# A one-column exponential ahead of the first bound, the last tile's transposes moved forward, and V2 of head pair 0 behind the norms

## The chip, the cores and the metric

The kernel runs on the 8 cores of one Trainium2 chip, the same program on each core with its own data. A core has TensorE (PE; its weight loads are shown as PEld), VectorE (DVE), ScalarE (ACT), GpSimd (POOL) and SyncE (SP), and 16 DMA engines. The metric is the device time in microseconds of the slowest core; lower is better. The cores exchange no data.

## The reference

One layer: LayerNorm, then attention and a mixture-of-experts FFN side by side, both added to the input. x is 4 x 4096 x 1024, with 16 heads of 64.

```python
xn = _layernorm(x, axis=-1)
x = x + _L0_attn_ref(xn, ...) + _L0_ffn_ref(xn, ...)
# attention
scores = jnp.einsum('bhqd,bhkd->bhqk', Q, K) / jnp.sqrt(jnp.float32(hd))
attn = jax.nn.softmax(scores, axis=-1)
out = jnp.einsum('bhqk,bhkd->bhqd', attn, V)
out = jax.nn.relu(out @ Wo + bo)          # then normalised over the row
# FFN: each token goes to its argmax expert of 8
inter = inter + mask * jax.nn.gelu(x @ W1[e] + b1[e], approximate=False)
y = inter @ Wo + bo + x                   # then LayerNorm with gamma, beta
```

## The kernel before

Each core has 2048 tokens of its own (half of one sequence of 4096) and needs keys and values of all 4096. The program has four stages, one behind the other: a prologue (to about 129 us), attention (to about 1163 us), the output projection (to about 1227 us), and the FFN.

**Prologue.** Sixteen steps each take a tile of 128 own tokens (float32 path, `xnf`) and one of 128 tokens of the other half (bf16 path, `xnb`). VectorE makes the statistics (L1459 to L1461), ScalarE the square root (L1216) and the normalised own tile `xnf` (L1197). TensorE transposes the own tile into `tp1` (L927) and the other one into `pb` (L937). VectorE copies `tp1` to `xtf` (L1452); ScalarE copies `pb` (L1202) and `xtf` (L1208) to the transposed activations `xnT`. TensorE also makes the router's scores of each own tile (`router`, L901 with the small transpose back at L893, which waits for VectorE's copy `stAB`, L1469).

**Projections of pair 0.** Heads are handled in 8 pairs. For pair 0 the prologue computes, in the order of the list that `groups_first()` returns, Q in 4 pieces of 512 tokens, K in 8, V in 8, and the norms NQ (4) and NK (8), which are column sums of the squares of Q and K (L818). A Q or K piece is 8 matmuls of 512 columns (L804), a V piece 32 of 128 columns (L811), a norm one of 512. All use two PSUM banks `fbAB` in turn: the piece with number f takes bank f % 2, and its first matmul waits until piece f - 2 has been read out. Q and K pieces are read by ScalarE (a square into `sqq`, L1185, and the copy to `QT` or `KT`, L1187), V pieces by VectorE (L1386), norms by a maximum on VectorE (L1394). NK6 names the norm of K piece 6, and so on. From step i = 7 on, TensorE's step i computes two keys of the list, the first ahead of the transposes into `pb`, the second behind them. The keys of the fourth block of the list (Q3, K3, K7, NQ3, NK3, NK7, and V pieces) come after the loop.

**The bound.** In place of a running maximum, the softmax takes an upper bound from the norms: when NK7 has been reduced, VectorE computes it in nine small instructions (`bound(0)`, L1408 to L1422) and releases `s_ng`. The first exponential of ScalarE (L1233) waits for it. ScalarE's program has all 1024 exponentials P of 128 x 1024 in one loop.

**Start of attention.** TensorE issues the scores of exponentials 0 and 1 (two PSUM buffers `sc`, L966), then the last router transpose, then the V pieces that the list has behind NK7, and only then the loop, in which scores n + 2 wait for exponential n. In the loop stand the values (L977), and in between the projections of the next pair (L855, L862), laid out by a table. The projections of pair 0 are all done by then.

Of the kernel before, what the change touches and what calls it, by code (L numbers as in the profile page):

```python
# [11 lines left out]
AF = mybir.ActivationFunctionType  # L12
# [23 lines left out]
def groups_first():  # L36

    out = []
    for k in range(2):
        out.append([("Q", k), ("K", k), ("K", 4 + k), ("V", k), ("NQ", k), ("NK", k),  # L40
                    ("V", 4 + k), ("NK", 4 + k)])
    out.append([("Q", 2), ("K", 2), ("K", 6), ("V", 2), ("NQ", 2), ("NK", 2), ("NK", 6)])
    out.append([("Q", 3), ("K", 3), ("K", 7), ("NQ", 3), ("NK", 3), ("NK", 7), ("V", 3), ("V", 6), ("V", 7)])
    return out


# [24 lines left out]
def index_of(g):  # L71

    seq = [x for blk in groups_first() for x in blk] if g == 0 else groups_fill(g)
    return {key: base_of(g) + i for i, key in enumerate(seq)}
# [34 lines left out]
def build():  # L109
# [42 lines left out]
    with ctx:  # L152
        E = ctx.enter_context

        def sb(stack, name, cols, dt):
            return stack.enter_context(nc.sbuf_tensor(name, [128, cols], dt))
# [6 lines left out]
        idf, w8, bcol = constf[:, 0:128], constf[:, 128:136], constf[:, 136:144]  # L163
# [9 lines left out]
        def part(cols):  # L173
            used[0] += cols
            return tiny[:, used[0] - cols:used[0]]

        epsA = part(1)
# [7 lines left out]
        sdp = [part(2) for j in range(2)]  # L185
# [101 lines left out]
        V = [None, None]  # L287
# [12 lines left out]
        xnf = [sb(st_c, f"xnf{j}", D, F32) for j in range(2)]  # L300
# [22 lines left out]
        def ps(stack, name, cols, dt):  # L323
            return stack.enter_context(nc.psum_tensor(name, [128, cols], dt))
# [9 lines left out]
        tp1 = [ps(pa, f"tp1_{j}", 1024, F32) for j in range(2)]  # L334
# [10 lines left out]
        def sem(name):  # L345
            return E(nc.semaphore(name))
# [9 lines left out]
        s_nm = sem("s_nm")  # L356
        s_np = sem("s_np")
        s_to = sem("s_to")
        s_tp = sem("s_tp")
        s_xf = sem("s_xf")  # L360
# [429 lines left out]
        def _(te):  # L790
# [92 lines left out]

            te.wait_ge(s_cst, 16 * 2)
            first = groups_first()

            def router(t):
# [18 lines left out]
            def project(key):  # L906
                for u in range(n_units(key[0])):
                    unit(key, u)

            for i in range(19):  # L910
                todo = []
                if i >= 7:
                    k, j = divmod(i - 7, 4)
                    todo = first[k][2 * j:2 * j + 2]
                    if j == 0:
                        te.wait_ge(s_w[0], 48)
                        te.wait_ge(s_xo, 4 * k + 4)
                        te.wait_ge(s_xp, 4 * k + 4)
                if 0 <= i - 3 < 16:
                    router(i - 3)  # L920
                t = i - 1
                if 0 <= t < 16:
                    te.wait_ge(s_nm, t + 1)
                    if t >= 2:
                        te.wait_ge(s_xf, t - 1)
                    for kc in range(8):
                        ins = te.transpose(tp1[t % 2][:, kc * 128:(kc + 1) * 128],  # L927
                                           xnf[t % 2][:, kc * 128:(kc + 1) * 128], idf[:, :])
                    ins.then_inc(s_to, 1)
                for key in todo[:1]:  # L930
                    project(key)
                if 0 <= t < 16:
                    te.wait_ge(s_np, t + 1)
                    if t >= 1:
                        te.wait_ge(s_xp, t)
                    for kc in range(8):
                        ins = te.transpose(pb[:, kc * 128:(kc + 1) * 128],  # L937
                                           xnb[t % 2][:, kc * 128:(kc + 1) * 128], idb[:, :])
                    ins.then_inc(s_tp, 1)
                for key in todo[1:]:  # L940
                    project(key)
            te.wait_ge(s_xo, 16)
# [138 lines left out]
            for tt in range(16):  # L1081
# [5 lines left out]
                for g in range(8):  # L1087
                    for hb in range(2):
                        ins = te.matmul(yp[tt % 2][:, hb * 512:(hb + 1) * 512],  # L1089
                                        O_u[:, tt * 1024 + g * 128:tt * 1024 + (g + 1) * 128],  # L1090
                                        wo[:, g * 1024 + hb * 512:g * 1024 + (hb + 1) * 512],
                                        start=(g == 0), stop=(g == 7))
# [9 lines left out]
            with te.If(n > 1):  # L1102
                with te.Fori(1, n) as _p:
                    meet(te)
                    te.wait_ge(f_li, 1)
                    for tt in range(16):
                        ins = te.matmul(zp[0][:, 0:3 * NBLK], oneR2[:, tt * 128:(tt + 1) * 128],
                                        oneB2[:, tt * 3 * NBLK:(tt + 1) * 3 * NBLK],
                                        start=(tt == 0), stop=(tt == 15))
# [53 lines left out]
        def _(se):  # L1163
# [26 lines left out]
            for i in range(20):  # L1190
                t = i - 1
                if 0 <= t < 16:
                    se.wait_ge(s_nr, t + 1)
                    if t >= 2:
                        se.wait_ge(s_to, t - 1)
                        se.wait_ge(s_xns[t % 2], 16 * (t // 2))
                    se.activation(out=xnf[t % 2][:, :], in_=xt[(2 * t) % 6][:, :], func=AF.Identity,  # L1197
                                  bias=nmp[t % 2][:, 0:1], scale=rsp[t % 2][:, 0:1]).then_inc(s_nm, 1)
                t = i - 2
                if 0 <= t < 16:  # L1200
                    se.wait_ge(s_tp, t + 1)
                    se.activation(out=xview[:, :, T + t * 128:T + (t + 1) * 128],  # L1202
                                  in_=pb[:, :].rearrange("p (k r) -> p k r", r=128),
                                  func=AF.Copy).then_inc(s_xp, 1)
                t = i - 3
                if 0 <= t < 16:
                    se.wait_ge(s_xf, t + 1)
                    se.activation(out=xview[:, :, t * 128:(t + 1) * 128],  # L1208
                                  in_=xtf[t % 2][:, :].rearrange("p (k r) -> p k r", r=128),
                                  func=AF.Copy).then_inc(s_xo, 1)  # L1210
                todo = first[(i - 8) // 4][(i % 4) * 2:(i % 4) * 2 + 2] if i >= 8 else []
                for key in todo[:1]:
                    project(key)
                if i < 16:
                    se.wait_ge(s_st, i + 1)
                    se.activation(out=sdp[i % 2][:, :],  # L1216
                                  in_=mvp[i % 2][:, :].rearrange("p (k s) -> p k s", s=2)[:, :, 1],
                                  func=AF.Sqrt, bias=epsA[:, :]).then_inc(s_sq, 1)
                for key in todo[1:]:
                    project(key)  # L1220
            for key in first[3]:
                project(key)


            se.wait_ge(s_np, 16)
            for n in range(1024):
                g = n // 128
# [570 lines left out]
```

## Time and profile before

| | us |
|---|---|
| median of 3 runs | 1741.78 |
| lowest and highest of the 3 | 1740.88, 1773.0 |
| the profiled execution | 1747.21 |
| its span (slowest core, core 3) | 1745.6 |
| spans of its 8 cores | 1728.9 to 1745.6 |

| engine | busy us | share of the span |
|---|---|---|
| PE | 1613.3 | 92% |
| ACT | 1295.5 | 74% |
| PEld | 960.5 | 55% |
| DVE | 813.8 | 47% |
| POOL | 543.1 | 31% |

The times of the trace are microseconds from the span's start on the core named. A busy time is the sum over an engine's instructions; since matmuls are pipelined, the duration of one (0.38 us for 512 columns) is longer than the distance to the next (about 0.22 us), and the distance is what a stream of them costs. The bracket at a row's end is the idle time ahead of it and what ended it.

### The profile page before, as it was taken

What the parts mean: (1) busy time and instruction counts of PE and PEld (TensorE: products, weight loads), DVE (VectorE), ACT (ScalarE), POOL (GpSimd) and SP (SyncE); (2) the same over time, 40 slices, a digit from 0 to 9 for tenths busy, and PEclk for the clock granted to TensorE, in tenths of its full rate; (3) what the DMA queues carried; (4) which work ended last, traced back from release to release, by engine and by line L of the source; (5) the groups of instructions that cost most, each with busy time, mean ns of one, the idle gap of its engine ahead of it and who ended that gap; (6) DMA issues with size and microseconds to landing.
All of it is one profiled execution on the core that took longest, in us unless ns stands there. A gap on an engine that the chain in (4) does not pass through costs nothing.

```text
span 1745.6 us, 43409 instructions; the slowest of 8 cores (1728.9 to 1745.6 us)
## 1 busy us (share of the span) xinstructions
PE 1613.3 (92%) x15960; PEld 960.5 (55%) x15960; DVE 813.8 (47%) x1491; ACT 1295.5 (74%) x1510; POOL 543.1 (31%) x861
## 2 busy tenths in 40 slices
PE   3879999999999999999999998889799999999996
PEld 3655555565565565565555553334566666666662
DVE  6852444553443443343343352247245354546645
ACT  4759999999999999999999999967633323232220
POOL 3222222233332222232222222232244343433320
PEclk8999999999999999999999999999999999999998
DMA  8836546548665455555555558737676566565531
GB/s 240 223 66 98 77 65 98 77 73 114 96 85 90 74 86 83 74 88 81 71 77 76 75 108 161 160 52 276 215 239 210 193 196 216 188 210 181 184 130 47
DMA packets 64609, 224.93 MB, mean 129 GB/s; under 512 B 14800, under 2 KB 17488, under 8 KB 55184
## 3 DMA queue, kind: packets, MB, share of 16 engines
q0 software_dynamic: 53888, 186.05, 52.3%
q1 hardware_dynamic: 9936, 35.72, 6.2%
q8 instruction: 138, 2.26, 0.5%
q14 instruction: 71, 0.58, 0.1%
q10 hardware_dynamic: 576, 0.32, 0.1%
HBM read 284.95 MB, written 96.99 MB: 219 GB/s over the span
## 4 chain that ended last, share of the span: by engine, by line
PE 69%; ACT 16%; issue 6%; DVE 6%; DMA 1%; another core or an unknown queue 1%; ACTq 0%; DVEq 0%; SPq 0%; POOL 0%; POOLq 0%
PE accAB L977 17%; ACT P L1233 15%; PE zp L744 14%; PE yp L757 12%; PE sc L966 10%; PE fbAB L855 8%; PE fbAB L862 4%; PE yp L1089 2%; DVE tiny L1459 1%; DMA xt<-xseq 1%; DVE tiny L1460 1%; PE yp L784 1%; PE fbAB L804 1%; DVE V L1386 1%
## 5 line engine op out<-in xcount | busy, mean ns | idle before, releaser
L1233 ACT ACTIVATE P<-sc,tiny 128x1024 bf16<-128x1024 f32 x1024 | 1031.5, 1216 | 6.7 <-PE sc L966 6.2
L977 PE MATMUL accAB<-P,V 64*128 64x512 bf16 x4096 | 619.2, 376 | 6.3 <-ACT P L1233 2.1
L651 POOL DMA_DIRECT2D w1bf<-w_c x512 | 251.6, 492 | 633.4 <-ACT P L1233 632.0
L966 PE MATMUL sc<-QT,KT 64*128 64x512 bf16 x2048 | 403.3, 378 | 34.8 <-ACT P L1233 28.3
L1138 ACT ACTIVATE hT<-zp,b1s 128x256 bf16<-128x256 f32 (+6 forms) x256 | 117.4, 462 | 238.4 <-PE zp L744 214.3
L744 PE MATMUL zp<-xeT,w1r 128*128 128x256 bf16 (+6 forms) x2048 | 276.2, 280 | 19.4 <-ACT hT L1138 18.5
L977 PEld LDWEIGHTS accAB<-P,V 64*128 64x128 bf16 x4096 | 225.4, 93 | 78.9 <-issue 29.3
L744 PEld LDWEIGHTS zp<-xeT,w1r 128*128 128x128 bf16 x2048 | 199.7, 98 | 105.5 <-issue 24.4
L757 PE MATMUL yp<-wo,hT 128*128 128x512 bf16 x1024 | 257.6, 379 | 0.0
L966 PEld LDWEIGHTS sc<-QT,KT 64*128 64x128 bf16 x2048 | 124.9, 93 | 231.8 <-issue 211.0
L855 PE MATMUL fbAB<-xnT,wqkv 64*128 64x512 bf16 (+1 forms) x1664 | 223.1, 335 | 1.2 <-DVE V L1386 0.9
L600 POOL DMA_INDIRECT w1r<-w1bf,widx x128 | 130.6, 1020 | 282.6 <-PE zp L744 234.5
L862 PEld LDWEIGHTS fbAB<-wqkv,xnT 64*128 64x128 bf16 x3584 | 131.1, 94 | 64.9 <-issue 11.6
L862 PE MATMUL fbAB<-wqkv,xnT 64*128 64x128 bf16 x3584 | 150.7, 216 | 3.8 <-DVE tiny L1394 3.8
L855 PEld LDWEIGHTS fbAB<-xnT,wqkv 64*128 64x128 bf16 x1664 | 92.0, 94 | 90.1 <-issue 14.5
L757 PEld LDWEIGHTS yp<-wo,hT 128*128 128x128 bf16 x1024 | 99.5, 98 | 75.3 <-issue 0.4
L1607 DVE RECIPROCAL rec<-sums 128x128 f32<-128x128 f32 x128 | 121.7, 950 | 9.9 <-DVE rec L1607 0.5
L1596 DVE COPY stAB<-accAB 128x1024 f32<-128x1024 f32 x32 | 39.2, 1224 | 178.4 <-PE accAB L977 178.4
L1386 DVE CAST V<-fbAB 128x1024 bf16<-128x1024 f32 (+1 forms) x36 | 39.8, 1105 | 167.2 <-PE fbAB L862 163.5
L1383 DVE TENSOR_SCALAR KT<-fbAB,small 128x1024 bf16<-128x1024 f32 x28 | 36.0, 1284 | 119.4 <-PE fbAB L855 119.4
L1136 ACT ACTIVATE hT<-zp,b1s 128x100 bf16<-128x100 f32 (+1 forms) x64 | 22.8, 356 | 78.3 <-PE zp L744 57.5
L1337 DVE SCALAR_TENSOR_TENSOR xb<-yp,tiny,xb 128x1024 f32<-128x1024 f32 (+1 forms) x18 | 22.0, 1224 | 100.7 <-PE yp L757 96.9
(174 smaller groups left out, 1186.8 us busy)
## 6 DMA issues: line engine op xcount, KB each, us to landing
w1bf<-w_c POOLq DMA_DIRECT2D x512, 128.0 KB, 3.1
xt<-xseq SPq DMA_DIRECT2D x32, 512.0 KB, 7.7
wo2bf<-wo_c POOLq DMA_DIRECT2D x64, 128.0 KB, 3.0
wo<-wo2bf SPq DMA_DIRECT2D x16, 512.0 KB, 5.1
res_scr<-rt SPq DMA_DIRECT2D x16, 512.0 KB, 4.0
xn_scr<-xnf POOLq DMA_DIRECT2D x16, 256.0 KB, 8.3
wqkv<-wq_c POOLq DMA_DIRECT2D x8, 256.0 KB, 5.7
wqkv<-wk_c POOLq DMA_DIRECT2D x8, 256.0 KB, 7.0
```

The source lines that it names most:

```text
L600: ge.indirect_dma_start(out=w1r[k % 8][:, :], out_offset=None, in_=w1bf[:, :], in_offset=bass.IndirectOffsetOnAxis(widx[:, k:k + 1], 0)).t ...
L651: ge.dma_start(out=w1bf[k * 128 + 32 * j:k * 128 + 32 * (j + 1), :], in_=w1_h[k][32 * j:32 * (j + 1)]).then_inc(s_w1c[k % 4], 16)
L744: ins = te.matmul(zp[z % 2][:, 0:CAPS[e]], w1r[k % 8][:, kc * 256 + (ic % 2) * 128:kc * 256 + (ic % 2 + 1) * 128], xeT[:, lo:lo + CAPS[e]] ...
L757: ins = te.matmul(yp[b % 2][:, hb * 512:(hb + 1) * 512], hT[:, lo:lo + 128], wo2[:, ic * 1024 + hb * 512:ic * 1024 + (hb + 1) * 512], star ...
L855: ins = te.matmul(fb[b][:, lo:hi], w[r0:r1, off:off + 128], xnT[r0:r1, u * S + i * 512 + lo:u * S + i * 512 + hi], start=(phase == 0 and u ...
L862: ins = te.matmul(fb[b][:, j * 128:(j + 1) * 128], xnT[r0:r1, k * S + tok:k * S + tok + 128], w[r0:r1, 2048 + k * 128:2048 + (k + 1) * 128 ...
L966: ins = te.matmul(sc[n % 2][:, h * 512:(h + 1) * 512], KT[g % 2][h * 64:(h + 1) * 64, c * 128:(c + 1) * 128], QT[g % 2][h * 64:(h + 1) * 6 ...
L977: return te.matmul(acc[h][:, :], V[(n // 128) % 2][lo:lo + 64, c * 192 + h * 64:c * 192 + h * 64 + 128], P[n % 7][lo:lo + 64, h * 512:(h + ...
L1138: se.activation(out=hT[:, ic * HR + lo:ic * HR + lo + n], in_=zp[z % 2][:, 0:n], func=AF.Gelu, bias=bias).then_inc(f_G, 1)
L1233: se.activation(out=P[n % 7][:, :], in_=sc[n % 2][:, :], func=AF.Exp, bias=negm[g % 2][:, :], scale=0.125).then_inc(s_P, 1)
L1386: ve.tensor_copy(out=V[g % 2][:, :].rearrange("p (c h d) -> p c h d", h=3, d=64)[:, 4 * i:4 * i + 4 * n, 0:3:2, :], in_=bank.rearrange("p ...
L1607: link(ve.reciprocal(out=rec[:, lo:lo + 128], in_=sums[:, lo:lo + 128]))
```

## The change

Four edits, all in the prologue:

1. `groups_first()`: V2 of pair 0 leaves the third block of the list and stands behind NK7 in the fourth, as the first of now four V pieces there.
2. TensorE: the eight transposes of an own tile become a function `turn(t)`; `turn(15)`, the last, is issued one step earlier, at the end of step 15 between the `pb` transposes and the second key, and not in step 16.
3. ScalarE: the last of the `xtf` to `xnT` copies (tile 15) is issued right behind that of tile 14, in step 17 and not in step 18.
4. ScalarE: an exponential of one column (128 x 1, its result is not used) is issued ahead of the wait for the bound.

```diff
     for k in range(2):
         out.append([("Q", k), ("K", k), ("K", 4 + k), ("V", k), ("NQ", k), ("NK", k),
                     ("V", 4 + k), ("NK", 4 + k)])
-    out.append([("Q", 2), ("K", 2), ("K", 6), ("V", 2), ("NQ", 2), ("NK", 2), ("NK", 6)])
-    out.append([("Q", 3), ("K", 3), ("K", 7), ("NQ", 3), ("NK", 3), ("NK", 7), ("V", 3), ("V", 6), ("V", 7)])
+    out.append([("Q", 2), ("K", 2), ("K", 6), ("NQ", 2), ("NK", 2), ("NK", 6)])
+    out.append([("Q", 3), ("K", 3), ("K", 7), ("NQ", 3), ("NK", 3), ("NK", 7), ("V", 2), ("V", 3), ("V", 6),
+                ("V", 7)])
...
+            def turn(t):
+                if t < 0:
+                    return
+                te.wait_ge(s_nm, t + 1)
+                if t >= 2:
+                    te.wait_ge(s_xf, t - 1)
+                for kc in range(8):
+                    ins = te.transpose(tp1[t % 2][:, kc * 128:(kc + 1) * 128],
+                                       xnf[t % 2][:, kc * 128:(kc + 1) * 128], idf[:, :])
+                ins.then_inc(s_to, 1)
...
-                if 0 <= t < 16:
-                    te.wait_ge(s_nm, t + 1)
-                    if t >= 2:
-                        te.wait_ge(s_xf, t - 1)
-                    for kc in range(8):
-                        ins = te.transpose(tp1[t % 2][:, kc * 128:(kc + 1) * 128],
-                                           xnf[t % 2][:, kc * 128:(kc + 1) * 128], idf[:, :])
-                    ins.then_inc(s_to, 1)
+                if t < 15:
+                    turn(t)
                 for key in todo[:1]:
                     project(key)
...
                     ins.then_inc(s_tp, 1)
+                if t == 14:
+                    turn(15)
                 for key in todo[1:]:
                     project(key)
...
-                t = i - 3
-                if 0 <= t < 16:
+                for t in (14, 15) if i == 17 else (i - 3,) if 3 <= i < 17 else ():
                     se.wait_ge(s_xf, t + 1)
                     se.activation(out=xview[:, :, t * 128:(t + 1) * 128],
                                   in_=xtf[t % 2][:, :].rearrange("p (k r) -> p k r", r=128),
...
+            se.activation(out=sdp[0][:, 0:1], in_=epsA[:, :], func=AF.Exp)
             se.wait_ge(s_np, 16)
```

On TensorE, at the end of the prologue's loop, the order before is this, from the projection Q2 (the first row) over K2, the router of tile 13, the transposes of tile 15 (tp), K6, the transposes into `pb`, V2 (L811), the router of tile 14, and NQ2 and NK2 (L818):

```order
L804 MATMUL fbAB<-xnT,wqkv 128x512 x8
L937 MATMUL pb<-constb,xnb 128x128 x8
L804 MATMUL fbAB<-xnT,wqkv 128x512 x8
L893 MATMUL lgp<-constf,stAB 128x8
L901 MATMUL lgp<-xtf,stAB 32x128 x8
L927 MATMUL tp_1<-constf,xnf 128x128 x8
L804 MATMUL fbAB<-xnT,wqkv 128x512 x8
L937 MATMUL pb<-constb,xnb 128x128 x8
L811 MATMUL fbAB<-wqkv,xnT 128x128 x32
L893 MATMUL lgp<-constf,stAB 128x8
L901 MATMUL lgp<-xtf,stAB 32x128 x8
L818 MATMUL fbAB<-sqq,constb 128x512 x2
```

And of the changed kernel, at the same place from Q2 on:

```order
L805 MATMUL fbAB<-xnT,wqkv 128x512 x8
L943 MATMUL pb<-constb,xnb 128x128 x8
L918 MATMUL tp_1<-constf,xnf 128x128 x8
L805 MATMUL fbAB<-xnT,wqkv 128x512 x8
L894 MATMUL lgp<-constf,stAB 128x8
L902 MATMUL lgp<-xtf,stAB 32x128 x8
L805 MATMUL fbAB<-xnT,wqkv 128x512 x8
L943 MATMUL pb<-constb,xnb 128x128 x8
L819 MATMUL fbAB<-sqq,constb 128x512
L894 MATMUL lgp<-constf,stAB 128x8
L902 MATMUL lgp<-xtf,stAB 32x128 x8
L819 MATMUL fbAB<-sqq,constb 128x512 x2
```

The transposes of tile 15 stand ahead of K2; V2 is gone; NQ2 stands behind the second `pb` transposes, and NK2 and NK6 behind the router of tile 14.

On ScalarE, behind the projections Q2 and K2, the order before was: `pb` of tile 15, `xtf` of tile 14, K6 (square and copy), `xtf` of tile 15, then Q3:

```order
L1202 ACTIVATE xnT<-pb 128x8x128
L1208 ACTIVATE xnT<-xtf 128x8x128
L1185 ACTIVATE sqq<-fbAB,small 128x512
L1187 ACTIVATE KT<-fbAB,small 128x512
L1208 ACTIVATE xnT<-xtf 128x8x128
L1185 ACTIVATE sqq<-fbAB,small 128x512
L1187 ACTIVATE QT<-fbAB,small 128x512
```

And of the changed kernel:

```order
L1210 ACTIVATE xnT<-pb 128x8x128
L1215 ACTIVATE xnT<-xtf 128x8x128 x2
L1193 ACTIVATE sqq<-fbAB,small 128x512
L1195 ACTIVATE KT<-fbAB,small 128x512
L1193 ACTIVATE sqq<-fbAB,small 128x512
L1195 ACTIVATE QT<-fbAB,small 128x512
```

Both copies from `xtf` now stand ahead of the square and the copy of K6.

On TensorE, around the first scores (sc) and the V pieces behind them, before:

```order
L804 MATMUL fbAB<-xnT,wqkv 128x512 x24
L818 MATMUL fbAB<-sqq,constb 128x512 x3
L966 MATMUL sc<-QT,KT 128x512 x4
L893 MATMUL lgp<-constf,stAB 128x8
L811 MATMUL fbAB<-wqkv,xnT 128x128 x96
L966 MATMUL sc<-QT,KT 128x512 x2
```

And of the changed kernel:

```order
L805 MATMUL fbAB<-xnT,wqkv 128x512 x24
L819 MATMUL fbAB<-sqq,constb 128x512 x3
L974 MATMUL sc<-QT,KT 128x512 x4
L894 MATMUL lgp<-constf,stAB 128x8
L812 MATMUL fbAB<-wqkv,xnT 128x128 x128
L974 MATMUL sc<-QT,KT 128x512 x2
```

Between the scores of exponential 1 and those of exponential 2 there are now 128 matmuls of V pieces, where there were 96.

## Rows read from the trace of the kernel before

**Rows 1.** The page: the chain that ended last, by engine.

```profile
PE 69%; ACT 16%; issue 6%; DVE 6%; DMA 1%; another core or an unknown queue 1%; ACTq 0%; DVEq 0%; SPq 0%; POOL 0%; POOLq 0%
```

**Rows 2.** The page: the exponentials, busy, mean ns, idle before them and its releaser.

```profile
L1233 ACT ACTIVATE P<-sc,tiny 128x1024 bf16<-128x1024 f32 x1024 | 1031.5, 1216 | 6.7 <-PE sc L966 6.2
```

**Rows 3.** Timeline of PE on core 3: start, us, instruction, [idle before <- releaser].

```profile
100.25 1.89 PE L804 MATMUL fbAB<-xnT,wqkv 128*128 128x512 bf16 x8
101.97 0.28 PE L893 MATMUL lgp<-constf,stAB 128*128 128x8 f32 x2
...
102.76 1.09 PE L927 MATMUL tp<-constf,xnf 128*128 128x128 f32 x8
103.78 1.89 PE L804 MATMUL fbAB<-xnT,wqkv 128*128 128x512 bf16 x8
105.50 0.61 PE L937 MATMUL pb<-constb,xnb 128*128 128x128 bf16 x8
105.95 1.95 PE L811 MATMUL fbAB<-wqkv,xnT 128*128 128x128 bf16 x32
107.73 0.34 PE L893 MATMUL lgp<-constf,stAB 128*128 128x8 f32 x2
...
109.59 0.78 PE L818 MATMUL fbAB<-sqq,constb 128*128 128x512 bf16 x2 [0.94 <-ACT KT L1187]
...
112.42 0.38 PE L818 MATMUL fbAB<-sqq,constb 128*128 128x512 bf16 x1 [1.35 <-DVE tiny L1394]
112.90 5.34 PE L804 MATMUL fbAB<-xnT,wqkv 128*128 128x512 bf16 x24
...
121.65 7.00 PE L811 MATMUL fbAB<-wqkv,xnT 128*128 128x128 bf16 x96
128.57 0.39 PE L966 MATMUL sc<-QT,KT 64*128 64x512 bf16 x2
```

**Rows 4.** Timeline of ACT on core 3, the same columns.

```profile
99.07 1.24 ACT L1197 ACTIVATE xnf<-xt,tiny 128x1024 f32<-128x1024 f32 x1 [1.60 <-DVE tiny L1444]
...
106.21 1.02 ACT L1202 ACTIVATE xnT<-pb 128x1024 bf16<-128x1024 bf16 x1 [1.42 <-PE pb L937]
107.13 1.05 ACT L1208 ACTIVATE xnT<-xtf 128x1024 bf16<-128x1024 f32 x1
108.08 0.68 ACT L1185 ACTIVATE sqq<-fbAB,small 128x512 bf16<-128x512 f32 x1
108.64 0.69 ACT L1187 ACTIVATE KT<-fbAB,small 128x512 bf16<-128x512 f32 x1
...
123.61 1.28 ACT L1233 ACT_TABLE_LOAD   x1 [3.95 <-DVE tiny L1422]
124.91 2.12 ACT L1233 ACTIVATE P<-sc,tiny 128x1024 bf16<-128x1024 f32 x2
129.07 1.11 ACT L1233 ACTIVATE P<-sc,tiny 128x1024 bf16<-128x1024 f32 x1 [2.04 <-PE sc L966]
```

**Rows 5.** Timeline of DVE on core 3: the casts of V6 and V7.

```profile
126.96 0.69 DVE L1386 CAST V<-fbAB 128x512 bf16<-128x512 f32 x1 [1.09 <-PE fbAB L811]
128.75 0.69 DVE L1386 CAST V<-fbAB 128x512 bf16<-128x512 f32 x1 [1.09 <-PE fbAB L811]
```

**Rows 6.** Busy time by stretch, core 3 (us, x instructions per engine); PEclk third from last.

```profile
122.00:123.00 1.00, 1.00 (x13) 1.00 (x11) 0.63 (x5) 0.00 (x0) 0.00 (x0) 0.50 0.00 0
...
126.00:127.00 1.00, 1.00 (x22) 1.00 (x20) 0.04 (x1) 1.00 (x2) 0.00 (x0) 1.00 0.00 0
```

**Rows 7.** Timeline of core 1, the V pieces on PE.

```profile
121.46 5.52 PE L811 MATMUL fbAB<-wqkv,xnT 128*128 128x128 bf16 x96
```

**Rows 8.** Timeline of core 4, PE: Q3, K3 and K7.

```profile
112.22 6.92 PE L804 MATMUL fbAB<-xnT,wqkv 128*128 128x512 bf16 x24
```

**Rows 9.** The FFN's first matmuls (L744) on core 3: what its idle time waited for.

```profile
  issue: 25.2, 14
```

**Rows 10.** The same on core 2.

```profile
  issue: 20.4, 17
```

## The prediction

> **What bounds the kernel now.** I read the page first. Its chain of work that ended last is 69% PE and 16% ACT [rows 1], which sounds as if TensorE set the whole time. The costliest group says more: the 1024 exponentials are busy for 1031.5 us, and ScalarE was idle ahead of them for 6.7 us in all, 6.2 of it behind TensorE's scores [rows 2]. So through attention ScalarE is full. Whatever delays its unbroken row of exponentials delays attention's end by as much, and the projection and the FFN start behind it. The question for this change is where that unbroken row begins.
>
> The timelines of core 3, the slowest, answer it. ScalarE loads the exponential's table at 123.61, as soon as the bound is there, computes exponentials 0 and 1 from 124.91 on (2.12 us), and then sits idle for 2.04 us until TensorE brings the scores of exponential 2; that one starts at 129.07 [rows 4]. TensorE has these scores late because three V pieces stand ahead of them: 96 matmuls, 121.65 to 128.57, and the scores at 128.57 directly behind [rows 3]. So the row starts at 129.07, and **what ends last ahead of it is the stretch of V pieces on TensorE**, not the bound and not the table. The core shows 2.04 us because its clock was granted at 0.50 in part of that stretch (1.2 GHz) and at 1.00 (2.4 GHz) later [rows 6]. Core 1 had the full clock and did the same 96 matmuls in 5.52 us, where core 3 needed 7.00 [rows 3, 7]. A stretch of 5.52 us from 121.65 would end at 127.17, still behind the end of exponential 1 (124.91 + 2.12 = 127.03 [rows 4]): also at full clock TensorE is the later one, by a little.
>
> **The one-column exponential.** It moves the table load, 1.28 us [rows 4], into the wait of 3.95 us ahead of it [rows 4], and with it exponential 0 starts about 1.3 us earlier relative to the bound. The wait holds the load, and the tiny activation itself, easily. But this only lengthens the idle time ahead of exponential 2. Worth on the path: 0. The cover that hides it is the stretch of V pieces; without it the edit would be worth 1.3.
>
> **V2 behind NK7.** In its new place it adds 32 matmuls ahead of scores 2. The price is read from the pace of the V pieces at full clock: the casts of V6 and V7 start 126.96 and 128.75 [rows 5], so 1.79 us a piece. Its old place agrees: from 105.95 to 107.73, 1.78 us [rows 3]. Cost on the path +1.79. Banks give no wait: V2 takes the bank of NK3, V6 that of V2, with V3's 1.79 us between them for a cast of 0.69 [rows 5].
>
> What does its leaving give back? In its old place V2 was followed by a wait of TensorE: NQ2 and NK2 at 109.59 waited 0.94 us for ScalarE's copy of K6, and NK6 at 112.42 another 1.35 us for VectorE, behind which Q3 starts at 112.90 [rows 3]. K6 itself was done at 105.50 on TensorE, ahead of V2; then ScalarE took the transposed tiles and K6 one after the other without a gap, from 106.21 to 108.64 + 0.69 = 109.33 [rows 4]. So V2 filled time in which TensorE would have waited for K6 anyway. Gain 0; the wait gets longer by what V2 took.
>
> **The transposes of tile 15.** Moved ahead of K2, they need the tile that ScalarE finishes at 99.07 + 1.24 = 100.31 [rows 4]. The signal needs about 0.26 us (109.33 to 109.59 [rows 3, 4]), so they start at 100.57, where K2 started at 100.25 before [rows 3]. They take 1.02 us there as here (102.76 to 103.78 [rows 3]); the order changes, the work does not. Net: K2, K6 and the `pb` transposes end 0.32 us later, and ScalarE takes `pb` at 106.53, not 106.21 [rows 4]. NQ2, behind them, needs only K2's bank and Q2's squares and doesn't wait.
>
> **The last copy from `xtf` ahead of K6.** ScalarE had the two `xnT` copies as one before K6 and one after. One starts 0.95 us before the next instruction (107.13 to 108.08 [rows 4]). Now both are ahead of K6: its copy ends 109.33 + 0.32 + 0.95 = 110.60. NK2 now takes the bank of K6 and waits for exactly this, so it starts at 110.86, where the pair of norms started at 109.59. Tile 15 is done earlier than before, but nobody is waiting for it.
>
> From there the order is as before with one less norm: two norm matmuls (now NK2 and NK6), the router of tile 15, VectorE's copy, then one maximum. Before, NK6 at 112.42 waited for that first maximum, 2.83 us behind 109.59 [rows 3]; now it is Q3 that waits for the first one, since NK2 is reduced first. Q3 starts at 110.86 + 2.83 = 113.69 against 112.90: **+0.79 us**. From Q3 over K3, K7, the last three norms and the scores to the V pieces nothing else changes, so this moves the start of the V pieces by as much, and the bound also.
>
> **Sum.** Front +0.79, V2 +1.79, table 0: exponential 2 at 129.07 + 2.58 = 131.65. Behind it ScalarE is full, so the whole 2.58 arrives at the end. Against the profiled execution 1747.21 + 2.6 = 1749.8; that execution lies 5.4 above the median of the three runs, which are the times to compare: 1741.78 + 2.6 = **1744.4 us**.
>
> Bounds of what the trace doesn't show in its new place: V2 costs 1.79 at full clock, and twice that if it is at 1.2 GHz. The front: at best Q3 comes a whole V piece earlier (-1.78, if the wait for K6 were not there); at worst +0.79 and a stretch at half clock. The tiny exponential lies between 0 and the 3.95 us of its cover, so nothing reaches the path.
>
> **A rule that speaks against the change.** Between the router of tile 14 and NK2 TensorE is now idle from about 107.3 (NQ2 and the router follow the `pb` transposes at once: 105.95 + 0.32 for its start, 0.2 for the norm and 0.79 for the router, as 101.97 to 102.76 [rows 3]) to 110.86, some 3.6 us in one piece, where it had 0.94 and 1.35. Core 4 shows what a lower clock costs behind these waits: Q3, K3 and K7 took 6.92 us there and 5.34 on core 3 [rows 3, 8], a difference of 1.58. The Trainium skill, TensorE: Matmul & The Clock Gate, section "Why this matters for your kernels", warns of exactly such idle gaps between bursts of matmuls, as the array falls back to half rate behind them. By that rule the changed kernel would take 1.6 us more than my sum; the trace agrees in so far as core 4 fell there and core 3 did not, so I keep it as a rival.
>
> **Rivals.**
>
> *The clock falls behind the new gap.* Place: Q3, K3, K7 on the slowest core. Price 1.58 on top: 1741.78 + 2.58 + 1.58 = 1745.9. For it: the gap is longer than any wait there now. Against: only one of the cores that I read lost clock in that stretch, and the sum already holds one such stretch, since core 3 was at half clock in its V pieces. Chance 0.22.
>
> *V2's old place comes free.* If Q3 starts a whole piece earlier, at 111.1, the front gives back what the V stretch costs: -1.78 + 1.79 = 0, so 1741.8. Against it stands K6, which ScalarE can't finish before 109.33, and the copy that is now ahead of it. Chance 0.12.
>
> *The table load counts.* If exponential 2 were late because of exponential 1, not because of TensorE (so if its scores come before 127.03), the earlier start would be worth up to 1.28: +0.79 - 1.28 = -0.5, 1741.3. For it: on a core with full clock the two ends are only 0.14 apart (127.17 and 127.03). Against: V2 pushes them 1.79 apart. Chance 0.06.
>
> *The FFN swallows the shift, and more* (the faster side). The FFN's first matmuls on core 3 sat idle for 25.2 us with no engine named, and 20.4 on core 2 [rows 9, 10]: weights come by gather, and the cores compete for memory. A shifted arrival can meet less of it. Price: the whole difference of 4.8 gone, 2.58 - 4.8 = -2.2, so 1739.6. It decides the sign from the point where those waits fall by more than 2.58. Against: the cores all shift alike, so their meeting doesn't change. Chance 0.10.
>
> **How the numbers follow.** The sum as worked out has 0.50, and the four rivals 0.22, 0.12, 0.06 and 0.10. The range: the likeliest case and the clock's (1744.4 and 1745.9) with V2 itself at half clock (+1.79, 1747.7) and the spread between executions (1747.21 was one, 5.4 above the median) give 1750.5 as the upper end; down to 1740.0 it holds the cases of 1741.8 and 1741.3 and part of the faster one. Every case is within 0.4% of the time before, far inside 2%, which is about what a measurement of this kernel tells from no change; hence faster by over 2% 0.01, slower by over 2% 0.01, the rest 0.98.
>
> **What would show it.** In the profile of the changed kernel: a table load near 120 instead of 123.6, and exponentials 0 and 1 with a longer idle time behind them, 2.04 + 1.28 + 1.79 = 5.1 us on a core like core 3, as the two shifts of 0.79 cancel, and some 3.5 on a core with full clock; 128 V matmuls in a row, 7.3 us at full clock; NK2 waiting about 3.6 us for the copy of K6; the start of Q3 14.6 us behind the start of the last `xnf` tile (113.69 - 99.07), where it was 13.8. I would be wrong in the step of K6 if Q3 starts earlier than before, and in the step of the V stretch if exponential 2 doesn't start 2 to 3 us later. The forecast as a whole is wrong if exponential 2 is late by 2.6 and the end is not: then attention or the FFN has slack that I don't see.

## The result, and the profile after

| | before | changed |
|---|---|---|
| median of 9 runs, us | 1741.78 | 1751.13 |
| ratio | | 1.0041, 95% interval 1.0024 to 1.0058 |
| the profiled execution, us | 1747.21 | 1757.2 |
| start of exponential 2 behind that of the last `xnf` tile, core 3, us | 30.00 | 33.96 |
| the same on all cores, us | 28.24 to 31.58 | 33.96 to 37.77 |

The changed kernel is slower, by 1741.78 x 0.0041 = 7.1 us (4.2 to 10.1). In the median two of the nine runs of the changed kernel count that a disturbance made 127 us longer and more; the ratios, and the median spans of single cores further down, leave such runs out. In a second set of rounds the ratio was 1.0009 (0.9983 to 1.0034). Such intervals are as wide as the effect itself, so the experiments below are read mostly in the trace, by one distance that each of the eight cores of an execution gives: from the start of the last `xnf` tile on ScalarE to the start of exponential 2. Below it is called **the lead-in**. Before, on core 3, it is 129.07 - 99.07 = 30.00 [rows 4].

The timeline of TensorE on core 3 of the changed kernel, over the places of [rows 3]: the moved transposes, NQ2 and the router of tile 14, NK2 and NK6, Q3 with K3 and K7, the V pieces, scores 2.

```profile
100.24 1.06 PE L918 MATMUL tp<-constf,xnf 128*128 128x128 f32 x8 [0.15 <-issue]
...
105.84 0.38 PE L819 MATMUL fbAB<-sqq,constb 128*128 128x512 bf16 x1
...
106.27 0.65 PE L902 MATMUL lgp<-xtf,stAB 128*32 128x128 f32 x16
110.42 1.01 PE L819 MATMUL fbAB<-sqq,constb 128*128 128x512 bf16 x2 [3.51 <-ACT KT L1195]
...
111.59 1.08 PE L902 MATMUL lgp<-xtf,stAB 128*32 128x128 f32 x16
113.91 7.93 PE L805 MATMUL fbAB<-xnT,wqkv 128*128 128x512 bf16 x24 [1.24 <-DVE tiny L1402]
...
124.98 7.31 PE L812 MATMUL fbAB<-wqkv,xnT 128*128 128x128 bf16 x128
132.22 0.39 PE L974 MATMUL sc<-QT,KT 64*128 64x512 bf16 x2
```

The wait for the copy of K6 is there with 3.51 us. Behind it the 24 matmuls of Q3, K3 and K7 take 7.93 us, where they took 5.34 [rows 3], and the router ahead of them 1.08 and not 0.65. The V stretch has its 128 matmuls in 7.31.

Busy time by stretch on the same core, with the granted clock (PEclk) as the third number from the end, in stretches of 2 us around that wait:

```profile
106.00:108.00 2.00, 0.91 (x20) 0.60 (x18) 0.88 (x2) 1.90 (x3) 0.00 (x0) 1.00 0.99 170
108.00:110.00 2.00, 0.00 (x0) 0.00 (x0) 0.01 (x1) 2.00 (x4) 0.00 (x0) 0.74 0.35 64
110.00:112.00 2.00, 1.57 (x12) 1.27 (x16) 0.00 (x0) 0.17 (x1) 0.00 (x0) 0.50 0.00 0
...
118.00:120.00 2.00, 2.00 (x8) 0.78 (x7) 0.00 (x0) 0.90 (x2) 0.00 (x0) 0.70 0.00 0
```

The clock falls from 1.00 to 0.50 (2.4 to 1.2 GHz) within the wait, in which TensorE did nothing, and comes back only when most of Q3, K3 and K7 is through.

ScalarE on core 3, against [rows 4]: the last `xnf`, the two copies from `xtf`, the copy of K6, the table load with the one-column exponential, exponentials 0 and 1, exponential 2.

```profile
98.75 1.24 ACT L1205 ACTIVATE xnf<-xt,tiny 128x1024 f32<-128x1024 f32 x1 [0.90 <-DVE tiny L1452]
...
107.02 1.99 ACT L1215 ACTIVATE xnT<-xtf 128x1024 bf16<-128x1024 f32 x2
...
109.48 0.69 ACT L1195 ACTIVATE KT<-fbAB,small 128x512 bf16<-128x512 f32 x1
...
123.28 1.28 ACT L1232 ACT_TABLE_LOAD   x1
124.57 0.20 ACT L1232 ACTIVATE tiny<-tiny 128x1 f32<-128x1 f32 x1
127.23 2.12 ACT L1241 ACTIVATE P<-sc,tiny 128x1024 bf16<-128x1024 f32 x2 [2.46 <-DVE tiny L1430]
132.71 1.11 ACT L1241 ACTIVATE P<-sc,tiny 128x1024 bf16<-128x1024 f32 x1 [3.36 <-PE sc L974]
```

The table load now lies in the wait for the bound, and the bound is still waited for 2.46 us behind it; exponential 2 waits for the scores for 3.36. The lead-in is 132.71 - 98.75 = 33.96.

On the page, of core 6, the chain and the row of the exponentials, against [rows 1, 2]:

```profile
PE 75%; ACT 14%; issue 5%; DVE 4%; DMA 1%; ACTq 0%; DVEq 0%; SPq 0%; POOL 0%; POOLq 0%
...
L1241 ACT ACTIVATE P<-sc,tiny 128x1024 bf16<-128x1024 f32 x1024 | 1038.4, 1205 | 20.0 <-PE sc L974 13.7
```

Cores 6 and 7 of this one execution are a case of their own, from the stretch 130 to 230 us of core 6:

```profile
130.00:230.00 100.00, 99.42 (x927) 54.89 (x927) 28.66 (x38) 87.46 (x81) 24.11 (x49) 0.81 0.50 68
```

The granted clock was 0.81 on the mean of that stretch, where core 3 had 1.00. There ScalarE was no longer full, and the last exponential came 1046.6 us behind exponential 2. On the other six cores it came 1032.0 to 1032.5 behind, as before (1032.1 to 1032.6). The second execution of the changed kernel had it at 1032.0 to 1033.6 on all cores. So these 14 us are not told of as the change's effect. The lower clock was there in the prologue already: from 100 to 135 us it was 0.72 on core 6 and 0.75 on core 7, against 0.85 on the other six, and these two have the longest lead-ins, 37.77 and 36.46.

### The profile page after: what moved, and what is told of

The parts are those of the page before. It is cut to its first block, busy times and chain, and to the rows that moved or that the text cites. A ratio compares the mean times of both kernels' runs of the same rounds, so it can differ in the third digit from the quotient of the medians.

```text
span 1755.6 us, 43411 instructions; the slowest of 8 cores (1739.8 to 1755.6 us)
## 1 busy us (share of the span) xinstructions
PE 1642.7 (94%) x15960; PEld 972.7 (55%) x15960; DVE 814.6 (46%) x1491; ACT 1303.5 (74%) x1511; POOL 545.7 (31%) x861
## 4 chain that ended last, share of the span: by engine, by line
PE 75%; ACT 14%; issue 5%; DVE 4%; DMA 1%; ACTq 0%; DVEq 0%; SPq 0%; POOL 0%; POOLq 0%
PE accAB L985 18%; PE zp L745 14%; ACT P L1241 13%; PE yp L758 13%; PE sc L974 11%; PE fbAB L856 8%; PE fbAB L863 4%; PE yp L1097 3%; PE fbAB L805 1%; PE fbAB L812 1%; DMA xt<-xseq 1%; PE yp L785 1%; DVE tiny L1467 1%; DVE tiny L1468 1%; DVE V L1394 1%
## 5 line engine op out<-in xcount | busy, mean ns | idle before, releaser
L985 PE MATMUL accAB<-P,V 64*128 64x512 bf16 x4096 | 628.5, 381 | 5.9 <-ACT P L1241 2.1
L974 PE MATMUL sc<-QT,KT 64*128 64x512 bf16 x2048 | 408.8, 383 | 33.6 <-ACT P L1241 28.0
L856 PE MATMUL fbAB<-xnT,wqkv 64*128 64x512 bf16 (+1 forms) x1664 | 228.2, 342 | 1.3 <-DVE V L1394 0.9
L1388 DVE TENSOR_SCALAR QT<-fbAB,small 128x1024 bf16<-128x1024 f32 x14 | 18.0, 1284 | 93.3 <-PE fbAB L856 93.3
```

What stands on the lines that cost most here:

```text
L856: ins = te.matmul(fb[b][:, lo:hi], w[r0:r1, off:off + 128], xnT[r0:r1, u * S + i * 512 + lo:u * S + i * 512 + hi], start=(phase == 0 and u ...
L974: ins = te.matmul(sc[n % 2][:, h * 512:(h + 1) * 512], KT[g % 2][h * 64:(h + 1) * 64, c * 128:(c + 1) * 128], QT[g % 2][h * 64:(h + 1) * 6 ...
L985: return te.matmul(acc[h][:, :], V[(n // 128) % 2][lo:lo + 64, c * 192 + h * 64:c * 192 + h * 64 + 128], P[n % 7][lo:lo + 64, h * 512:(h + ...
```

## The experiments

Two theories stood against each other. Both have the V2 piece in the path with 1.8 us. A: the rest of the loss is TensorE's clock, which falls behind the long wait that V2 leaves ahead of NK2. B: the rest comes from the moved work itself, whatever the clock. The lead-ins, in us, with the wait ahead of NK2 (for `v2_stays`, ahead of NQ2) and the number of the 8 cores on which Q3, K3 and K7 took more than the 5.34 us of the full clock:

| kernel | wait ahead of the norms | cores of 8 with over 5.34 us | lead-in, mean of 8 | lowest and highest |
|---|---|---|---|---|
| before | 0.94 | 1 | 29.15 | 28.24, 31.58 |
| changed | 3.51 | 8 | 35.08 | 33.96, 37.77 |
| `after_again`, the same | 3.5 | 8 | 33.65 | 32.74, 34.69 |
| `v2_only` | 2.56 | 8 | 31.94 | 31.75, 32.15 |
| `copy_back` | 2.56 | 8 | 32.53 | 31.85, 33.74 |
| `v2_stays` | 1.88 | 8 | 31.51 | 30.46, 32.57 |
| `v2_twice` | 1.62 | 5 | 31.62 | 30.44, 33.93 |
| `v2_fill` | none | 0 | 30.50 | 30.42, 30.56 |
| `exp_only` | 0.94 | 2 | 28.88 | 28.24, 31.65 |
| `k6_first` | 0.97 | 5 | 30.32 | 28.24, 31.71 |
| `v3_gap` | 0.94 | 3 | 27.53 | 26.96, 28.67 |
| `v3_k6` | 0.97 | 0 | 26.97 | 26.96, 26.99 |
| `v3_k6_again` | 0.97 | 2 | 27.40 | 26.96, 28.68 |

Without cores 6 and 7 the mean of the changed kernel's first execution is 34.40. The V pieces behind have a clock of their own, which the third column doesn't hold: before, they took 7.00 to 7.02 us and not 5.52 on cores 3, 4 and 5. The profiled executions of `copy_back` and `v2_twice` took 1765.83 and 1767.06 us; that was lost on cores 4 and 5 behind attention (590 to 601 us from the last exponential to the end, 567 to 575 on the other six).

**Edit 1 alone (`v2_only`).** The kernel before with the new list:

```diff
-    out.append([("Q", 2), ("K", 2), ("K", 6), ("V", 2), ("NQ", 2), ("NK", 2), ("NK", 6)])
+    out.append([("Q", 2), ("K", 2), ("K", 6), ("NQ", 2), ("NK", 2), ("NK", 6)])
```

and V2 ahead of V3 in the next one.

> Only edit 1: V2 behind NK7, the transposes, the copy and the table load as in the kernel before. Measure: start of exponential 2 behind the start of the last xnf tile on the same core; before 28.2 to 28.4 us with the full clock, 30.0 with half clock in the V pieces, after 34.0 to 34.7 on six cores. Theory A (TensorE's clock falls behind the one long wait that V2 leaves): K6 is copied as early as before, so NK2 starts 10.5 behind xnf, the wait ahead of it is 2.6, Q3 starts at 13.35 (13.83 before); with a lower clock on part of the cores 31 to 33. Theory B (the clock has nothing to do with the gap, only the added work counts): 28.3 - 0.5 + 1.8 = 29.6 on every core. Time: A +2 to +4 us, B +1.3 us against the kernel before.

Lead-in 31.75 to 32.15; Q3 started 13.06 behind `xnf` on two cores and up to 14.01 on the others, and the 24 matmuls took 6.86 to 8.20 on all of them. A, and on every core rather than on a part. On core 3:

```profile
112.78 8.07 PE L805 MATMUL fbAB<-xnT,wqkv 128*128 128x512 bf16 x24 [1.24 <-DVE tiny L1395]
```

This Q3, at 112.78, is 0.77 us nearer to `xnf` than before (13.06 against 13.83), so V2's leaving does give something back at the front. The ratio, 0.9996 (0.9949 to 1.0043), doesn't resolve it.

**Edits 2, 3 and 4 alone (`v2_stays`).** The changed kernel with the old list.

> Edits 2, 3 and 4 without edit 1: V2 keeps its old place, the rest as in the changed kernel. The copy of K6 is late by 0.32 + 0.95, so Q3 starts 13.83 + 1.27 = 15.1 behind xnf. V2 fills the gap, TensorE waits about 2.0 us in one piece. Theory A (clock falls behind the long gap): the clock holds, Q3, K3, K7 take 5.34 us, exponential 2 at 28.3 + 1.3 = 29.6 on most cores; time +1.3 us against before. Theory B (what is lost beyond the added work comes from the later copy of K6 and the moved transposes themselves): Q3, K3, K7 take 7 to 8 us here too, exponential 2 at 31.5 to 33.

On this A failed as I had put it. The wait was 1.88 us and V2 was in its place, yet all eight cores lost clock. The timeline of TensorE, core 3:

```profile
110.94 0.61 PE L818 MATMUL fbAB<-sqq,constb 128*128 128x512 bf16 x2 [1.88 <-ACT KT L1194]
...
113.60 0.38 PE L818 MATMUL fbAB<-sqq,constb 128*128 128x512 bf16 x1 [1.35 <-DVE tiny L1401]
114.08 6.90 PE L804 MATMUL fbAB<-xnT,wqkv 128*128 128x512 bf16 x24
```

Two waits, 1.88 and 1.35, cost the clock here, where 0.94 and 1.35 [rows 3] had cost it on one core. It isn't one long gap that is needed. B's numbers aren't met either: the 24 matmuls took 6.45 to 6.91 us and not 7 to 8, and four of the eight lead-ins lie below its 31.5. Q3 started at 14.82 on seven cores and not at 15.1. Ratio 1.0033 (0.9979 to 1.0087).

Taken apart, then, edit 1 alone lengthens the mean lead-in by 2.8 us and the other three by 2.4. V2 is about half of the loss.

**Edit 3 undone (`copy_back`).** In the changed kernel:

```diff
-                for t in (14, 15) if i == 17 else (i - 3,) if 3 <= i < 17 else ():
+                for t in (i - 3,) if 3 <= i < 19 else ():
```

> The changed kernel with edit 3 undone: the last xtf copy again behind K6. K6 is copied 0.95 earlier, so Q3 starts 13.7 behind xnf where the changed kernel has 14.9 to 15.2; the wait ahead of NK2 is 2.6 us and not 3.5. Theory A (clock): the shorter wait lets the clock fall on fewer cores or for less; exponential 2 between 29.9 (no core falls) and 32.5. Theory B: exactly 0.95 us less than the changed kernel, 33.0 to 33.8 on every core.

The wait was 2.56, 0.95 less; the mean lead-in fell by 1.1 against the second execution of the changed kernel and by 2.5 against the first (1.9 without its cores 6 and 7). So the shorter wait is there, and the clock was lost on all cores still. B's bounds (33.0 to 33.8) are missed by six cores, A's upper one by two. Ratio 1.0046 (0.9986 to 1.0106).

**The wait filled by half (`v2_twice`) and in full (`v2_fill`).** In the changed kernel, ahead of the keys of step 17; `v2_fill` goes over the four j twice:

```diff
+                if i == 17:
+                    for j in range(4):
+                        for kc in range(8):
+                            tok = (8 + j) * 128
+                            te.matmul(tp1[0][:, j * 128:(j + 1) * 128],
+                                      xnT[:, kc * S + tok:kc * S + tok + 128],
+                                      wqkv[0][:, 2048 + kc * 128:2048 + (kc + 1) * 128],
+                                      start=(kc == 0), stop=(kc == 7))
```

> The changed kernel, and 32 extra matmuls with V2's operands into a free PSUM tile, ahead of NK2 where TensorE waits; their result is not used. The real V2 stays behind NK7. Nothing else moves: K6 is copied as late as in the changed kernel. The wait is 1.75 us and not 3.5. Theory A (the clock falls behind the idle gap): Q3 at 14.6 behind xnf, Q3, K3, K7 in 5.34 us at full clock, exponential 2 at 28.3 + 2.58 = 30.9, 3 to 4 us earlier than in the changed kernel though TensorE does more; time +2.6 us against before. Theory B (the extra comes from elsewhere): as the changed kernel, 34.0 to 34.7.

> As v2_twice, with the extra matmuls twice, 64 in all, so that the wait ahead of NK2 is filled (3.5 - 3.56 = none left); their result is not used. The wait of 1.24 us ahead of Q3 stays. Theory A (the clock falls behind the idle gap and the longer it is the surer): Q3 at 14.2 to 14.4 behind xnf, Q3, K3, K7 in 5.34 us on most or all cores, exponential 2 at 30.5 to 30.8; the clock from 100 to 135 us as in the kernel before, 0.95 to 1.00, where the changed kernel has 0.85. Theory B (something else of the changed order): 7 us and 34 as in the changed kernel.

`v2_twice`: three cores kept the clock, with 5.34 us and lead-ins of 30.44 to 30.57; five lost it, 31.78 to 33.93. Ratio 1.0007 (0.9978 to 1.0035). `v2_fill`: all eight kept it. TensorE, core 3:

```profile
107.35 3.75 PE L940 MATMUL tp<-wqkv,xnT 128*128 128x128 bf16 x64
110.94 0.60 PE L819 MATMUL fbAB<-sqq,constb 128*128 128x512 bf16 x2
...
113.47 5.34 PE L805 MATMUL fbAB<-xnT,wqkv 128*128 128x512 bf16 x24 [1.24 <-DVE tiny L1410]
...
122.01 7.31 PE L812 MATMUL fbAB<-wqkv,xnT 128*128 128x128 bf16 x128
```

With 64 matmuls more than the changed kernel, TensorE reaches exponential 2's scores 3.2 to 4.6 us sooner (mean lead-in 30.50 against 33.65 and 35.08). B is out: the moved work is all there in the same order, and only the idle time was taken away. The granted clock from 100 to 135 us was 1.00 on all eight cores, against 0.72 to 0.90 in the changed kernel's two executions. The row of core 3 in the changed kernel, then in `v2_fill`:

```profile
100.00:135.00 35.00, 28.05 (x274) 17.69 (x272) 11.04 (x27) 17.84 (x23) 6.17 (x10) 0.85 0.21 35
```

```profile
100.00:135.00 35.00, 31.44 (x371) 21.98 (x371) 12.08 (x29) 21.29 (x27) 7.86 (x13) 1.00 0.32 53
```

Ratio 1.0008 (0.9989 to 1.0027).

**Edit 4 alone (`exp_only`).**

```diff
+            se.activation(out=sdp[0][:, 0:1], in_=epsA[:, :], func=AF.Exp)
             se.wait_ge(s_np, 16)
```

> Only edit 4, the one-column exponential, on the kernel before. Theory A (V pieces on TensorE hold exponential 2): exponential 0 starts 1.3 us earlier, 24.5 behind xnf and not 25.8, and exponential 2 stays at 28.2 to 28.4 on cores at full clock and 30.0 on others; time 0 us. Theory B (the table load was on the path): exponential 2 also 0.5 to 1.3 us earlier on cores at full clock.

ScalarE on core 0:

```profile
121.94 1.28 ACT L1225 ACT_TABLE_LOAD   x1
...
125.89 2.12 ACT L1234 ACTIVATE P<-sc,tiny 128x1024 bf16<-128x1024 f32 x2 [2.46 <-DVE tiny L1423]
129.57 1.11 ACT L1234 ACTIVATE P<-sc,tiny 128x1024 bf16<-128x1024 f32 x1 [1.56 <-PE sc L966]
```

Exponential 0 came 24.55 us behind `xnf` where it came 25.84, and exponential 2 at 28.24 to 28.39 on the six cores that kept the clock, as on the five cores before with the full clock (28.24 to 28.40). Worth nothing on the path. Ratio 1.0015 (0.9974 to 1.0056).

**The opposite of edit 3 (`k6_first`).** In the kernel before, ScalarE's K6 goes ahead of the `xtf` copy of tile 14:

```diff
+                if i == 17:
+                    project(("K", 6))
                 t = i - 3
```

and is left out of the keys of step 17.

> The kernel before with the opposite of edit 3: ScalarE takes K6 ahead of the copy of xtf of tile 14, so K6 is done 0.95 us earlier and TensorE's wait of 0.94 ahead of the norms goes. V2 and all else as before. Theory A (the copy of K6 sets the start of Q3): Q3 starts 12.9 to 13.4 behind xnf and not 13.83, exponential 2 at 27.3 to 27.9 at full clock, 0.4 to 0.9 us earlier, and no core has half clock in Q3, K3, K7. Theory B (VectorE's cast of V2 and the router set it): Q3 stays at 13.6 to 13.8.

A miss. Q3 stayed at 13.83 on every core. TensorE on core 1 (NQ2, NK2, Q3 with K3 and K7), and VectorE's cast of V2 there:

```profile
109.65 0.38 PE L818 MATMUL fbAB<-sqq,constb 128*128 128x512 bf16 x1
111.00 0.38 PE L818 MATMUL fbAB<-sqq,constb 128*128 128x512 bf16 x1 [0.98 <-DVE V L1390]
...
113.91 5.34 PE L804 MATMUL fbAB<-xnT,wqkv 128*128 128x512 bf16 x24
```

```profile
110.07 0.68 DVE L1390 CAST V<-fbAB 128x512 bf16<-128x512 f32 x1
```

NQ2 no longer waits, but NK2 takes the bank of V2, and waits for V2's cast, which stands behind VectorE's copy of the router of tile 14. The kernel before had the same cast at the same place, on core 3 at

```profile
109.06 0.68 DVE L1386 CAST V<-fbAB 128x512 bf16<-128x512 f32 x1
```

It ended at 109.74. Of the pair of norms in [rows 3], NQ2 started at 109.59, behind K6's copy, but NK2 at 109.59 + 0.78 - 0.38 = 109.99, behind this cast: 0.40 behind NQ2, where the distance without a wait is 0.22 (0.60 - 0.38 in `v2_fill`). So what set Q3 before was V2's cast, as theory B had it, and not K6's copy. Five cores lost clock; whether the new place of the wait does that, or the chance that also shows as 0 to 3 of 8 in the other kernels with a wait of 0.94 to 0.97, one execution doesn't tell. Ratio 0.9986 (0.9955 to 1.0017).

**A V piece forward instead of backward (`v3_gap`, `v3_k6`).** The kernel before with edit 4; V3, its first 28 matmuls, goes into the PSUM bank that `pb` left, where TensorE waits for K7:

```diff
             for key in first[3][:6]:
                 project(key)
+                if key == ("NQ", 3):
+                    for u in range(7):
+                        unit(("V", 3), u)
...
-                bank = fb[f % 2]
+                bank = acc[0] if key == ("V", 3) else fb[f % 2]
```

with V7 waiting for NK3's bank and the cast reading the new one. `v3_k6` has the edit of `k6_first` too.

> The kernel before with edit 4 and V3 moved forward instead of V2 backward: 28 of its 32 matmuls go into a free PSUM bank while TensorE waits for the copy of K7 ahead of NK3, the last 4 and the cast stay where they were. The V stretch between scores 1 and 2 falls from 96 matmuls to 68. Theory A (the V stretch is what holds exponential 2, the table load is hidden behind it): exponential 2 at 26.6 to 27.4 behind xnf where before has 28.2 to 31.6, since now exponentials 0 and 1 set it and the early table load counts; the wait filled keeps the clock in the V stretch; time -1 to -3 us. Theory B (attention's start isn't what sets the end): exponential 2 earlier but the last exponential not.

> The kernel of v3_gap with that of k6_first. Theory A: the bound comes 0.4 to 0.9 us earlier too and both waits of TensorE shrink; exponential 2 at 26.0 to 26.6 behind xnf, 2 to 3 us ahead of the kernel before on most cores, 8 ahead of the changed one; the last exponential 1032.0 to 1032.8 behind it as in every other run. Time -2 to -4 us, ratio 0.998 to 0.999. Theory B: the clock falls in another place and takes 1.5 us back.

TensorE on core 3 of `v3_k6` (V3, NK3 and NK7, V6 and V7, scores 2), and its exponentials:

```profile
119.86 1.72 PE L813 MATMUL accAB<-wqkv,xnT 128*128 128x128 bf16 x28
121.42 0.59 PE L820 MATMUL fbAB<-sqq,constb 128*128 128x512 bf16 x2
...
123.34 3.73 PE L813 MATMUL fbAB<-wqkv,xnT 128*128 128x128 bf16 x64
127.01 0.39 PE L971 MATMUL sc<-QT,KT 64*128 64x512 bf16 x2
```

```profile
125.14 2.12 ACT L1246 ACTIVATE P<-sc,tiny 128x1024 bf16<-128x1024 f32 x2 [2.50 <-DVE tiny L1435]
127.50 1.11 ACT L1246 ACTIVATE P<-sc,tiny 128x1024 bf16<-128x1024 f32 x1 [0.24 <-PE sc L971]
```

Exponential 2 follows exponential 1 after 0.24 us. The scores still start directly behind the V pieces (3.73 us from 123.34), so TensorE is still the later one, by this 0.24. Had the table been loaded behind the bound, exponential 1 would end some 1.3 us later and set the start; the early load would then be worth about 1 us here. That is an estimate from the 1.29 us of `exp_only`; no run has V3 forward without edit 4. Lead-ins of 26.96 to 26.99 on all cores of `v3_k6` and on the five of `v3_gap` that kept the clock. The part of `k6_first` adds nothing (Q3 at 13.82 or 13.83 in both), so A's 26.0 to 26.6 was missed. Ratios 0.9975 (0.9932 to 1.0018) and 0.9976 (0.9945 to 1.0008).

**The changed kernel and `v3_k6` side by side.**

> The changed kernel again, beside the next one on the same chip. Exponential 2 at 34.0 to 34.7 behind xnf on each core, the last one 1032.0 to 1032.8 behind it where the clock isn't lost later, and the time 4 to 8 us above the kernel before, of which 5.3 are the start of exponential 2.

> The kernel of v3_k6 again: exponential 2 at 26.96 behind xnf on all cores, against 28.2 to 31.6 before and 34.0 to 34.7 in the changed kernel. Theory A (the start of exponential 2 passes through to the end): 1.3 to 3 us faster than the kernel before and 7 to 9 faster than the changed kernel. Theory B (the gap closes later): no difference that the rounds show.

Lead-ins 33.65 and 27.40 on the mean, 6.3 us apart. Medians 1747.52 and 1742.04; ratios to the kernel before 1.0009 (0.9983 to 1.0034) and 1.0000 (0.9973 to 1.0027). So the trace shows that `v3_k6` gets into attention 1.8 to 2.2 us ahead of the kernel before; that the slowest core finishes earlier isn't shown by the ratios. What hides it is the work behind attention: from the last exponential to the span's end it took 583.9 us on core 3 before and 578.0 in the changed kernel, 568.1 on core 4 before, and 593.4 on core 1 of `v3_k6`.

The spans of the single cores see through that. For each core the median of its span was taken over the executions of these rounds, and the difference to the kernel before averaged over the eight cores: +3.8 us for the changed kernel (3.1 to 4.9; every core longer, by 2.9 to 5.0), +0.5 for `v2_fill` (0.0 to 2.9), -2.4 for `v3_k6` (-3.0 to -0.2; every core shorter, by 1.6 to 3.5). The brackets are 95% intervals, from resampling the executions. Against each other the changed kernel lies 3.3 above `v2_fill` (1.1 to 4.2) and 6.2 above `v3_k6` (4.0 to 7.2), where the mean lead-ins differ by 3.15 and 6.26. In the earlier rounds `v2_only` was at +2.7, `v2_stays` at +2.4, `v2_twice` at +1.8, `exp_only` at +0.2, `k6_first` at 0.0, `v3_gap` at -2.8 and `v3_k6` at -3.0; `copy_back` had +2.6 on six cores, and +15.2 and +12.7 on cores 4 and 5, which no change of the prologue explains. So what exponential 2 gains or loses does arrive at the end of a core.

## Why the prediction was right or wrong

**What bounds: right.** The last exponential comes 1031.9 to 1033.6 us behind exponential 2 in every kernel run here, on all cores but the two named, so the start of exponential 2 passes through. On the means, the last one stood at 1160.7 before and, on the six cores, at 1165.9 in the changed kernel: 5.2 later, for a lead-in that is 5.2 longer (34.4 against 29.15, with `xnf` itself within 0.1). From there to the end of a core it passes through as well, by the median spans above.

**The table load, 0: right**, shown by `exp_only`. The load was to come near 120; on core 3 it came at 123.28, since the squares and copies of Q3, K3 and K7 ahead of it were late with TensorE, and in `v2_fill` at 120.25.

**V2 behind NK7, +1.79: right.** The V stretch at full clock takes 7.31 for 5.52 [rows 7].

**The front, +0.79: mis-sized, and the wait misread.** At full clock it measured +0.39 to +0.40 (Q3 at 14.22 or 14.23 on most cores of `v2_fill` and `v2_twice`, 13.83 before). The step that failed is "VectorE's copy, then one maximum", which I sized from 109.59 as 2.83 us. At full clock it is 2.53 (110.94 to 113.47 in `v2_fill`). Of the 0.3 less, 0.18 is NK2's own wait for the bank of V2, which is gone with V2: the prediction read both norms as waiting for K6's copy. The other 0.11 lies between the start of the first maximum and TensorE's next start, 0.94 us before and 0.83 in `v2_fill`; its cause isn't shown. The transposes also took 0.9 and not 1.02. "Gain 0" for V2's leaving was thus too low: the sum gives back 0.48 of its own (NK2 1.27 later, Q3 only 0.79), and `v2_only` shows 0.77. In the changed kernel itself, at half clock, Q3 started at 14.86 to 15.21 on fourteen of the sixteen cores, where 14.6 was forecast.

With both terms the sum at full clock is 28.3 + 0.40 + 1.79 = 30.5, and `v2_fill` has 30.50 on the mean.

**The likeliest case: wrong.** The step is the one that left the clock out of the sum and gave "the clock falls behind the new gap" 0.22 on the ground that few cores fell before. It fell on all eight cores, in both executions. Its price was low also: 1.58 was one core's, behind the same waits of 0.94 and 1.35 as on core 3 (its trace has no record of NQ2); here the 24 matmuls took 6.7 to 8.3 us, 1.3 to 3.0 more, the norms and the router ahead of them ran at half clock as well, and on seven of sixteen cores the V stretch was hit again (8.6 to 9.7 us). Together 2.2 to 4.2 us above 30.5 (cores 6 and 7 of the first execution aside, which lie 7.3 and 6.0 above it). I had "2 to 3 us later" for exponential 2; it was 4.5 later on the mean of the second execution and 5.2 on the six cores of the first. The idle gaps that TensorE: Matmul & The Clock Gate of the Trainium skill, section "Why this matters for your kernels", warns of were the right thing to weigh. The trace agrees with it in `v2_fill` against the changed kernel (30.50 against 33.65 and 35.08). That the clock is lost without one long gap too is what `v2_stays` adds. The loss should have been in the sum.

**The size.** Forecast +2.6, measured +7.1 (4.2 to 10.1) in the first rounds and +1.6 (-3.0 to +5.9) in the second; the trace puts the later start of attention at 4.5 to 5.2, and the median spans of the cores grew by 3.8. The direction was right, and within 2% it was. The median of 1751.13 lies 0.6 above the range's upper end, the ratio's 1748.9 inside. That it lies inside is partly luck: with the clock's rival and V2 at half clock the range reached 1747.7, and only the allowance for the spread between executions took it to 1750.5.

**The other rivals.** V2's old place came free by 0.77 us at most (`v2_only`), not by 1.78, and in the changed kernel Q3 was later, not earlier. The table load doesn't count as long as the V stretch is whole; that it counts in `v3_gap` is an estimate. The FFN doesn't swallow the shift: its length varies from core to core by more than the shift, but the median span of every core grew. What makes the rest of the 7.1 us of the first rounds isn't shown. Why the clock was 0.81 on two cores of one execution stays open.

## What to carry to other kernels

Moving work out of a wait of TensorE has two prices: its duration in the new place, and the idle time in the old one, behind which the following matmuls may run at half clock; here the second was the larger (2.2 to 4.2 us against 1.8), and the later copy of K6 had its part in it. Before work is deferred past the point at which a full engine starts, look at whether a piece from behind that point can be pulled into the wait instead. For an effect of a few microseconds in a kernel of 1740, a distance inside the trace, taken on all cores, decides what the time of the slowest core can't, and the median spans of the single cores show whether it arrives at the end.

## What was not expected of the hardware

The clock was lost with no single wait above 1.9 us: waits of 1.88 and 1.35 us, with 1.3 us of work between them, took it on eight of eight cores, and 1.62 and 1.24 on five. Waits of 0.94 and 1.35 took it on one, two and three (the kernel before, `exp_only`, `v3_gap`), 0.97 and 1.35 on five, none and two (`k6_first` and the two executions of `v3_k6`). A wait of 1.24 alone (`v2_fill`) took it on none. With the same program the lead-ins of the cores differ by up to 3.3 us through this and through half clock in the V pieces (28.24 to 31.58 before), while at full clock they agree within 0.15 us (`v2_fill`).
